# Step sizes by ScalarE's own softplus function in a decoder on one Trainium2 core

## The edit

The bias pass out of PSUM applies the softplus function, and the steps "dtb", "series", "err", "ln" and "dtf" are gone, with the tile `series`. After the softplus the table of exponential and logarithm is loaded again. The setup's pieces that stood before "series", "err" and "ln" now stand before the first sequence's "dtu", first "ub" and first "dec". The wait for the output product two sequences back moves from "soft" to "dtu". The handicaps of the planner have new values.

```diff
@@ front_steps
-    add(7, "h", SCALAR, 1.1, ["hT", Far("front", "dtf", 1)])
+    add(7, "h", SCALAR, 1.1, ["hT", Far("front", "soft", 1)])
...
     for q in range(2):
-        add(32 + q, ("dt", q), PE, 0.9, ["low"], psum=(1, ("dtb", q)))
-        add(33 + q, ("dtb", q), SCALAR, 0.95, [("dt", q)])
-    add(36, "soft", SCALAR, 3.3, [("dtb", 1), Far("cross", "out", 2)], ["abs", "ex"])
-    add(39, "series", POOL, 8.4, ["soft"], ["se0", "se1", "se2"])
-    add(47, "err", DVE, 1.3, ["series"])
-    add(49, "ln", SCALAR, 1.0, ["err"])
-    add(50, "dtf", DVE, 6.4, ["ln"], ["sub", "small", "cp"])
-    add(57, "dtu", POOL, 4.5, ["dtf"], ["y0"])
+        add(32 + q, ("dt", q), PE, 0.9, ["low"], psum=(1, "soft"))
+    add(34, "soft", SCALAR, 4.6, [("dt", 0), ("dt", 1)])
+    add(39, "dtu", POOL, 4.5, ["soft", Far("cross", "out", 2)], ["y0"])
@@ LEANS
-    "perceiver": Lean(426, {PE: 0.01, DVE: 0.32, SCALAR: 0.31, POOL: 1.47}),
-    "causal": Lean(236, {PE: 0.03, DVE: 0.19, SCALAR: 0.54, POOL: 1.56}),
-    "cross": Lean(146, {PE: -0.15, DVE: 0.07, SCALAR: -0.13, POOL: 1.69}),
-    "scan": Lean(37, {PE: -0.03, DVE: 0.49, SCALAR: 0.63, POOL: 3.14}),
-    "front": Lean(-25, {PE: -0.33, DVE: -0.41, SCALAR: 27.72, POOL: 13.85}),
-    "ahead": Lean(3346, {PE: 13.83, DVE: 29.15, SCALAR: 10.27, POOL: 14.6}),
+    "perceiver": Lean(426, {PE: 0.01, DVE: 0.32, SCALAR: 0.41, POOL: -0.45}),
+    "causal": Lean(236, {PE: 0.03, DVE: 0.1, SCALAR: 0.47, POOL: 1.65}),
+    "cross": Lean(146, {PE: -0.15, DVE: 0.12, SCALAR: -0.1, POOL: 1.22}),
+    "scan": Lean(30, {PE: -0.0, DVE: 0.75, SCALAR: 0.68, POOL: 4.32}),
+    "front": Lean(-49, {PE: -0.17, DVE: -0.31, SCALAR: 30.86, POOL: 6.9}),
+    "ahead": Lean(3377, {PE: 33.13, DVE: 50.9, SCALAR: 15.24, POOL: 15.29}),
@@ scalar_front
-            elif k == "dtb":
-                q = s[1]
-                g.wait_ge(*R.done(b, ("dt", q)))
+            elif k == "soft":
                 if b >= 2:
                     g.wait_ge(*S.done(b - 2, ("dec", NS // 2 - 1, NI - 1)))
-                for c in range(2):
-                    m = e.activation(dt[:, 2 * q + c, :], bank_of(R, b, ("dt", q))[:, c * T:(c + 1) * T], ACT.Identity,
-                                     bias=W["m_b_dt"][:, 2 * q + c:2 * q + c + 1])
+                for q in range(2):
+                    g.wait_ge(*R.done(b, ("dt", q)))
+                    for c in range(2):
+                        m = e.activation(dt[:, 2 * q + c, :], bank_of(R, b, ("dt", q))[:, c * T:(c + 1) * T], ACT.Softplus,
+                                         bias=W["m_b_dt"][:, 2 * q + c:2 * q + c + 1])
                 m.then_inc(*R.inc(b, s))
-            elif k == "soft":
-                ...
-            elif k == "ln":
-                ...
+                e.preload_act_table_set(EXP_LN)
@@ gpsimd_front, dtu
-                g.wait_ge(*R.done(b, "dtf"))
+                g.wait_ge(*R.done(b, "soft"))
+                if b >= 2:
+                    g.wait_ge(*C.done(b - 2, "out"))
@@ setup pieces
-                if (strand, b, s) == ("front", 0, "err"):
+                if (strand, b, s) == ("scan", 0, ("ub", 0, 0)):
...
-                if (strand, b, s) == ("front", 0, "ln"):
+                if (strand, b, s) == ("scan", 0, ("dec", 0, 0)):
...
-                if (strand, b, s) == ("front", 0, "series"):
+                if (strand, b, s) == ("front", 0, "dtu"):
```

More of the change, by code:

```diff
@@ L20 @@
 RNE = 12582912.0
-SERIES_BELOW = 0.003898640415657323
 EXP_LN = "natural_log_exp_and_others"
@@ L245, in scan_steps @@
         t = 9.7 * n
-        add(t - 2, ("B", n), PE, 0.3, [("sc", n - 1, 0) if n else Far("scan", ("sc", NS // 2 - 1, 1), 1), Far("front", "dtf", 0)],
+        add(t - 2, ("B", n), PE, 0.3, [("sc", n - 1, 0) if n else Far("scan", ("sc", NS // 2 - 1, 1), 1), Far("front", "soft", 0)],
             psum=(1, ("ub", n, 1)))
@@ L250, in scan_steps @@
             i = n * 2 + c // 2
-            add(t - 1 + 1.2 * c, ("dec", n, c), SCALAR, 1.02, [Far("front", "dtf", 0), ("sc", n - 1, i % 2) if n else Far("scan", ("sc", NS // 2 - 1, i % 2), 1)])
+            add(t - 1 + 1.2 * c, ("dec", n, c), SCALAR, 1.02, [Far("front", "soft", 0), ("sc", n - 1, i % 2) if n else Far("scan", ("sc", NS // 2 - 1, i % 2), 1)])
         for i in range(2):
@@ L609, in decoder_kernel @@
         m_tmp = sb(ph1, "m_tmp", [P, NI, T])[:]
-        small = m_tmp.bitcast(I32)
-        series = sb(ph1, "series", [P, NI, T])
         dt_low = m_tmp[6 * NS:6 * NS + DR, 2, :]
@@ L844, in vector_front @@
                 e.tensor_copy(split[4 * NS:6 * NS, :], r[4 * NS:6 * NS]).then_inc(*R.inc(b, s))
[L845 to L857, removed]
         def scalar_front(e, g, b, s):
@@ L864, in scalar_front @@
                 if b:
-                    g.wait_ge(*R.done(b - 1, "dtf"))
+                    g.wait_ge(*R.done(b - 1, "soft"))
                 for c in range(ND):
@@ L888, in scalar_front @@
                 e.preload_act_table_set(EXP_LN)
-            elif k == "dtb":
-                q = s[1]
-                g.wait_ge(*R.done(b, ("dt", q)))
+            elif k == "soft":
                 if b >= 2:
                     g.wait_ge(*S.done(b - 2, ("dec", NS // 2 - 1, NI - 1)))
-                for c in range(2):
-                    m = e.activation(dt[:, 2 * q + c, :], bank_of(R, b, ("dt", q))[:, c * T:(c + 1) * T], ACT.Identity,
-                                     bias=W["m_b_dt"][:, 2 * q + c:2 * q + c + 1])
-                m.then_inc(*R.inc(b, s))
-            elif k == "soft":
[L899 to L906, removed]
-            elif k == "ln":
-                g.wait_ge(*R.done(b, "err"))
-                e.activation(y[:], y[:], ACT.Ln).then_inc(*R.inc(b, s))
+                for q in range(2):
[3 more added lines that the diff above has]
+                                         bias=W["m_b_dt"][:, 2 * q + c:2 * q + c + 1])
+                m.then_inc(*R.inc(b, s))
+                e.preload_act_table_set(EXP_LN)
         def gpsimd_front(e, g, b, s):
```

## What the kernel has to compute

```python
u = silu(conv(h @ W_in_x)); z = h @ W_in_z
dt, Bm, Cm = split(u @ W_x)               # 16, 16 and 16 columns
dt = softplus(dt @ W_dt + b_dt)           # the step sizes, 256 x 512
dA = exp(dt * A)                          # A = -exp(A_log)
dBu = (dt * u) * Bm
h_t = dA_t * h_(t-1) + dBu_t              # for each of 16 states
y = (sum over states of h_t * C_t + u * Dp) * silu(z)
x = x + y @ W_out
```

## Where the time went without the edit

| what | value |
|---|---|
| time, median of 3 | 3963.97 us (3955.41 to 3964.61) |
| profiled execution: its own time, and its span | 3964.47 us, 3962.7 us |
| busy share of the span: PE, DVE, ACT, POOL | 84%, 69%, 57%, 52% |
| granted clock, mean | 0.928 of full speed |
| first 200 us: PE busy, granted clock | 44.19 us, 0.65 |
| 600 to 3000 us: distance of the 8.9 us product at L1002 from one sequence to the next | 203 us |
| 600 to 3400 us: PE waits on POOL's normalised scores (L1475 on L1599), on the causal ones (L1145 on L1392) | 90.0 us, 18.9 us |
| DVE, step sizes (L848, L851, L853, L855, L857), x16 | 134.2 us in all |
| POOL, series (L919, L922), x16 | 162.3 us in all |
| ACT, four passes over 128x1024 (L900, L902, L906, L909), x16 | 67.6 us in all |
| ACT, bias pass out of PSUM (L895), 128x256, x64 | 25.3 us in all |
| first sequence, setup's scaling on ACT (L1953) | 66.36 to 70.43 us |
| first sequence, setup's rounding and clipping on DVE (L1922, L1924) | 68.47 to 77.86 us |

### One profiled run, no edit

One profiled execution on the slowest core, in us unless ns is written; L12 is line 12 of the kernel. 1 busy time (PEld: TensorE's weight loads), 2 busy tenths in 40 slices (PEclk: granted clock), 3 DMA queues, 4 the chain that ended last, 5 costly groups with the idle time before them and its releaser, 6 DMA issues.

```text
span 3962.7 us, 52058 instructions
## 1 busy us (share of the span) xinstructions
PE 3310.1 (84%) x19044; PEld 2407.4 (61%) x19044; DVE 2720.8 (69%) x3799; ACT 2264.0 (57%) x5134; POOL 2070.7 (52%) x2001
## 2 busy tenths in 40 slices
PE   2157899888889898989898989898989899778978
PEld 1135667666667676767676767676766676553437
DVE  4877777686867777777777777777776742314885
ACT  3335575666666666666666666666666645433652
POOL 1566566566665656574757575756565542110321
PEclk7568999999999999999999999999999999889989
DMA  3012122121212212121212121212121222200002
GB/s 118 0 36 64 55 59 71 55 67 54 68 58 64 62 63 60 53 69 56 67 54 70 46 66 53 73 53 69 57 67 50 75 69 81 75 30 14 0 0 77
DMA packets 304303, 225.88 MB, mean 57 GB/s; under 512 B 25856, under 2 KB 298144, under 8 KB 299440
## 3 DMA queue, kind: packets, MB, share of 16 engines
q1 hardware_dynamic: 304048, 222.55, 18.3%
HBM read 209.90 MB, written 12.58 MB: 56 GB/s over the span
## 4 chain that ended last, share of the span: by engine, by line
PE 62%; DVE 15%; POOL 10%; ACT 5%; issue 5%; DMA 2%; SPq 1%; DVEq 0%; POOLq 0%; ACTq 0%
PE banks L1002 10%; PE banks L1485 5%; PE banks L1117 5%; POOL x_attn L1599 4%; PE banks L1475 4%; PE banks L1452 3%; PE banks L1095 3%; PE banks L1448 3%; PE banks L788 3%; PE banks L1446 3%; PE banks L1716 3%; PE banks L1464 3%; DVE states L958 2%; PE banks L1155 2%; PE banks L1725 2%
## 5 line engine op out<-in xcount | busy, mean ns | idle before, releaser
L1599 POOL TENSOR_SCALAR x_attn<-x_attn,x_stat 128x333 f32<-128x333 f32 x512 | 390.9, 777 | 436.7 <-DVE x_stat L1526 436.5
L958 DVE TENSOR_TENSOR_SCAN states<-decay,states 128x1024 f32<-128x1024 f32 x256 | 615.1, 2415 | 0.8 <-ACT decay L972 0.6
L972 ACT ACTIVATE decay<-dtT,a_neg 128x255 f32<-128x255 f32 x1024 | 443.2, 499 | 116.5 <-DVE states L958 111.3
L952 DVE TENSOR_TENSOR states<-uT,banks 128x1024 f32<-128x1024 f32 x256 | 310.5, 1214 | 172.6 <-POOL y_sum L989 120.4
L1580 ACT ACTIVATE x_attn<-banks 128x768 f32<-128x768 f32 x256 | 207.0, 809 | 375.1 <-PE banks L1475 375.0
L987 POOL TENSOR_TENSOR y_sum<-y_sum,states 128x512 f32<-128x512 f32 x256 | 334.8, 1308 | 160.3 <-DVE states L962 160.2
L1522 DVE TENSOR_REDUCE x_stat<-banks 128x2 f32<-128x666 f32 x256 | 215.9, 843 | 212.4 <-PE banks L1467 209.2
L989 POOL TENSOR_TENSOR y_sum<-y_sum,states 128x512 f32<-128x512 f32 x256 | 350.3, 1369 | 20.1
L1475 PE MATMUL banks<-ident,x_attn 128*128 128x128 f32 x1536 | 228.1, 287 | 128.5 <-POOL x_attn L1599 119.7
L1392 POOL TENSOR_SCALAR a_attn<-a_attn,a_stat 128x128 f32<-128x128 f32 (+1 forms) x512 | 282.9, 571 | 82.9 <-DVE a_stat L1255 82.7
L962 DVE TENSOR_TENSOR states<-states,banks 128x1024 f32<-128x1024 f32 x256 | 304.2, 1201 | 0.0
(11 more groups left out here) (256 smaller groups left out, 7753.4 us busy)
## 6 DMA issues: line engine op xcount, KB each, us to landing
cross_w<-w_ternary SPq DMA_DIRECT2D x32, 1024.0 KB, 4.8
a_weight<-a_wq_scaled SPq DMA_DIRECT2D x128, 128.0 KB, 2.5
a_weight<-a_wk SPq DMA_DIRECT2D x128, 128.0 KB, 2.5
a_weight<-a_wv SPq DMA_DIRECT2D x128, 128.0 KB, 2.4
x_weight<-p_wq_scaled SPq DMA_DIRECT2D x128, 128.0 KB, 2.5
x_weight<-p_wk SPq DMA_DIRECT2D x128, 128.0 KB, 2.5
x_weight<-p_wv SPq DMA_DIRECT2D x128, 128.0 KB, 2.4
wo<-a_wo SPq DMA_DIRECT2D x16, 1024.0 KB, 5.9
```

The lines of the kernel that those rows point to most:

```text
L952: e.tensor_tensor(state[i], uT[b % 2][:, 2 * i:2 * i + 2, :].unsqueeze(2).to_broadcast([P, 2, 2, T]), each("B"), ALU.mult).then_inc(*S.inc ...
L958: e.tensor_tensor_scan(f, d, f, 0.0, ALU.mult, ALU.add).then_inc(*S.inc(b, s))
L972: m = e.activation(decay[c // 2][:, c % 2, q, 1:T], dtT[b % 2][:, c, 1:T], ACT.Exp, scale=a_neg[:, c, 2 * n + q:2 * n + q + 1])
L1599: m = e.tensor_scalar(pr, pr, stat[:, 2, j:j + 1], 1.0, ALU.mult, ALU.mult)
```

## Expected

PE was taken to set the steady pace, its work unchanged, with gains from its waits and a shorter start: 3964 - 15 (start) - 20 (steady part) = 3929 us, 8 times in 10 between 3890 and 3960.

## On the chip

Change in run time: -4.5%.

The changed kernel takes 3782.38 us in the median (3778.74 to 3784.78, 4 runs) against 3963.36 us (3955.41 to 3964.61, 4 runs): 181 us less, a ratio of 0.9547 with a 95% interval of 0.9530 to 0.9563. The profiled execution has a span of 3776.9 us, 185.8 us less than before.

The account below looks back on a forecast made before the run.

Parts of the forecast that it names:

- if 18 us less foreign work on DVE and POOL shortens them by 1.5 us a sequence: Steady part: PE's waits, mostly round trips of the attention strands, POOL's first, shorten by 1.5 us a sequence.
- the whole steady part of the sum: Steady part: PE idles about 23 us a sequence; shorter waits over 13 sequences save 20 us.
- only as a risk: Rival's new order: fits the real durations worse, part of the way to 3982 us; slower by over 0.3%: chance 0.06.
- the change takes nothing from PE: Steady part: PE sets the pace, busy 444 of 500 us at 0.96 clock, and loses no work.
- 15 us forecast: Start: first scan about 10 us earlier, plus about 5 from the second sequence's work no longer cutting in.
- the setup's rounding would move in front of the first scan: Start: the setup's scaling on ACT, then rounding and clipping on DVE, stand straight before the first "ub".
- it would still take 9.4 us: Start: the setup's scaling, rounding and clipping were put at 9.4 us, with DVE ending them near 78 us.
- not 10: Start: the first scan was to begin about 10 us earlier.
- 5 were forecast: During the first scan: the second sequence's series and DVE chain no longer cut in, about 5 us more.
- The step sizes' own cost: ACT, per sequence: softplus pass costs what the bias pass costs; four passes (4.2 us) go, two 1.28 us loads come, net 1.7 us.
- The forecast's way to the other side: Steady part: worse-fitting order, and softplus with table loads delays ACT passes 3 us a sequence: 3982 us; slower by over 0.3%: 0.06.
- The chain of the step sizes: Start: a shorter chain for the first sequence before PE has much to do; the steady gain was put on shorter waits.

## Afterwards

### Why the prediction was wrong

The forecast was 3929 us, between 3890 and 3960; the time is 3782 us. The direction was right, the size a fifth of what came.

**The main cause.** The change takes 8.4 us of DVE and 10.1 us of POOL out of each sequence, and the planner, with new handicaps, uses it for a shorter order: eight sequences of the middle went from 1625.0 to 1529.5 us, 203.1 to 191.2 us each. Neither half does it alone. The changed program in the old order took 3887.6 us against 3962.5 before (75 us, of which 30 at the start), and the new order took 105 us off that. With five passes like the deleted ones (5.7 us a sequence) put back on DVE where nothing waits for them, the new order took 3875.9 us; with four such passes (8.4 us) put back on POOL, 3893.8. The new steps, planned with the old handicaps, took 3907.2 us, and the old steps, planned with the new ones, 4029.3 us.

**The step that failed: "if 18 us less foreign work on DVE and POOL shortens them by 1.5 us a sequence".** It was a guess, and it was the whole steady part of the sum. In the old order the relief is worth 3.4 us a sequence in the middle (203.1 to 199.7), over twice the guess; in the order that was searched for it, 11.9 us. The new order was mentioned only as a risk, though the diff changes the handicap of all six strands. Its effect on PE can be read: waits for POOL's normalised scores fell from 59.9 to 19.8 us in eight sequences, with 3.9 us at most before and 1.1 after. With the old order kept and the same work gone they stayed at 48.9 us, again 3.9 at most. With DVE's or POOL's passes put back into the new order they stayed at 19.6 and 19.8 us in eight sequences: the order sets these waits, and not the amount of work. What the passes cost there is another wait of PE, once a sequence, for normalised rows from DVE that it turns (52.9 us in eight sequences with the passes on DVE, 39.7 with those on POOL).

How such a wait arises, in the timelines of DVE, POOL and PE of the kernel before (start us, length us):

```profile
1320.12 1.02 DVE L1250 TENSOR_REDUCE a_stat<-banks 128x2 f32<-128x256 f32 x2 [1.13 <-PE banks L1136]
1321.06 1.21 DVE L952 TENSOR_TENSOR states<-uT,banks 128x1024 f32<-128x1024 f32 x1
1322.18 0.16 DVE L1526 RECIPROCAL x_stat<-x_stat 128x2 f32<-128x2 f32 x1
```

```profile
1322.44 3.11 POOL L1599 TENSOR_SCALAR x_attn<-x_attn,x_stat 128x333 f32<-128x333 f32 x2 [4.89 <-DVE x_stat L1526]
```

```profile
1325.61 0.88 PE L1475 MATMUL banks<-ident,x_attn 128*128 128x128 f32 x6 [3.86 <-POOL x_attn L1599]
```

A reciprocal of 0.16 us, whose input ScalarE had ready at 1320.8 us, stands in DVE's list behind the scan's "ub" of 1.21 us; POOL idles 4.89 us for it, then normalises for 3.11 us, and PE idles 3.86 us. The same two instructions of POOL take 1.06 us elsewhere (at 1373.79 us); here a reduction and a scan run on DVE beside them. None of this is the deleted work. It is the old interleaving, which deleting the series does not change; the new one has no wait for POOL's scores over 1.1 us in that stretch.

**The step that was left out: PE's own busy time.** The forecast had it that "the change takes nothing from PE", and took PE's busy time as given. The same matmuls take 4.7 us less a sequence (1448.4 to 1410.8 us in eight), at a granted clock of 0.97 instead of 0.96 in the mean. A projection of the causal attention (128x256) shows it most: 423 ns in the mean before over the whole kernel, 394 after, at a median of 379 ns in both. In this pair 7.2 us less idle time go with 4.7 us less busy time, but other runs show that this is no fixed rate. With five passes put back on DVE, the eight sequences in the middle of the new order read

```profile
1038.29:2617.61 1579.32, 1416.34 (x8992) 1076.82 (x8992) 1188.87 (x1737) 1016.38 (x2473) 882.83 (x944) 0.96 0.21 63
```

which is 5.5 us more idle time a sequence than after the change and only 0.7 us more busy time. The old steps in an order searched for them idle 5.1 us less a sequence than before and are busy only 0.1 us less. Nor is it the mean clock alone: the changed program in the old order has 0.97 too, and its matmuls take 3.4 us a sequence longer. How much of the 4.7 us the clock gives stays open.

**The start was half of what it is: 15 us forecast, 32 us measured** (first matmul of the ternary feed-forward at 302.2 and 270.2 us). That the setup's rounding would move in front of the first scan was right. That it would still take 9.4 us was not: it took 5.7, for it had taken 9.4 beside the series on POOL. It also began 3.6 us earlier, which the forecast had not counted: the setup's scaling on ACT, whose result it rounds, started at 62.73 us instead of 66.36. Half of that is the softplus's own passes before it, which are gone, and half that the pass out of PSUM itself started 1.8 us earlier (60.58 against 62.35). So the first scan starts 18.7 us earlier and not 10. In the kernel before, the second sequence's series and DVE chain cut in between states of this scan; without them its last gate ends at 178.1 instead of 209.1 us, 12 us more where 5 were forecast. That this gain comes from the steps and not from the order is shown by the old order kept: its first such matmul starts at 271.7 us.

**The step sizes' own cost was right.** The softplus pass takes 473 ns for 128x256, the bias pass took 471. The two added table loads are 1.28 us each, as forecast. ACT is 22 us less busy over the whole kernel. The forecast's way to the other side had the loads hold up ACT passes that PE waits for by 3 us a sequence. PE's waits for ACT's exponentials of the causal scores did grow, from none to 14.9 us in eight sequences. The loads alone do not make them: the changed program in the old order has the same loads and no such wait in its eight sequences. The Trainium skill, page "ScalarE: Activation LUTs", section "What ACT_TABLE_LOAD costs", says that an ACTIVATE runs at the same rate for every function, and this trace agrees. It also puts a switch at 1.28 us of load and 1.38 us of drain; here no drain shows. In this run of ACT after, each instruction starts 10 to 20 ns behind the end of the one before it:

```profile
1190.82 1.02 ACT L1507 ACTIVATE x_kvT<-banks,p_ln_l_b_sb,p_ln_l_w_sb 128x256 f32<-128x256 f32 x2
1191.86 1.28 ACT L874 ACT_TABLE_LOAD   x1
1193.15 1.57 ACT L874 ACTIVATE dtT<-banks,m_b_dt_sb 128x256 f32<-128x256 f32 x4
1194.73 1.28 ACT L877 ACT_TABLE_LOAD   x1
1196.03 0.91 ACT L934 ACTIVATE decay<-dtT,a_neg 128x255 f32<-128x255 f32 x2
```

**The chain of the step sizes plays no part behind the start**, as the forecast took it. Before, the product of step size and input for one sequence was done at 1298.91 + 2.35 = 1301.3 us, and the scan that reads it began only at 1372.4 us: 71 us of slack. A row of POOL's timeline and one of DVE's, of the kernel before:

```profile
1298.91 2.35 POOL L929 TENSOR_TENSOR uT<-dtT,uT 128x1024 f32<-128x1024 f32 x1
...
1372.40 1.22 DVE L952 TENSOR_TENSOR states<-uT,banks 128x1024 f32<-128x1024 f32 x1 [1.25 <-PE banks L939]
```

**Part of the gain was there without the change.** The planner of the kernel before counted 8.4 us for the series and 7.7 us for the DVE steps, and they took 10.1 and 8.4 us of busy time and more with their gaps. With durations near those of the trace (10.1, 2.2 and 8.0 us) and a new search, the old steps took 3910.7 us, 49 us less, so at most 132 of the 181 us need the change. The durations and the search were changed together, so what each gave stays open, and so does whether a longer search would bring the old steps lower.

### What to carry to other kernels

When several streams of work share engines by a fixed order, price a removal twice: in the old order (here 75 us), and with the order searched anew for what is left (here 105 us more). Give the planner the durations of the trace and search again before anything is removed, so that the removal is not credited with what this brings (here 49 us for both). Do not take PE's busy time as given either: the same matmuls took 181.1 us a sequence before and 176.3 after, and how much of it comes back differed from order to order.

### What the runs showed of the hardware

Two-input passes of POOL and passes of DVE, over 32-bit tiles in SBUF, slow each other down when they run at the same time. In the start of the kernel before, three passes of the series took 10.92 us, and the two scans on DVE beside them 6.76 us. DVE's timeline and then POOL's, before:

```profile
122.33 6.76 DVE L958 TENSOR_TENSOR_SCAN states<-decay,states 128x1024 f32<-128x1024 f32 x2
```

```profile
122.74 10.92 POOL L922 TENSOR_TENSOR series<-series,m_tmp 128x1024 f32<-128x1024 f32 x3
```

Two scans take 4.46 us elsewhere (at 92.04 us), and one pass of the series 2.34 us at best, so three about 7.0. Both engines together need 11.33 us here (122.33 to 133.66), about what they would need one after the other (an estimate: 4.46 + 7.0 us). DVE's one-input passes of the setup's rounding pay too: two of them took 3.25 and 3.36 us beside the series, and 1.23 and 1.22 us after the change. The series passes had 3.03 us in the mean over the kernel. The mean scan went from 2.415 to 2.332 us over the kernel, the two accumulations on POOL (1.308 and 1.369 us) to 1.283 each, and the scaling of the causal scores on POOL from 571 to 523 ns. The Trainium skill, page "SBUF — State Buffer", section "Who interferes with whom", calls the port pair that DVE and GpSimd share an exclusive lock, and says that a DVE instruction with two SBUF inputs contends with a GpSimd instruction that reads SBUF; the trace agrees that both pay, and does not show which of the two held the lock.
